# Two-layer head over 5120 features: another order of the last joins, and the first loads all issued by one engine

### Which function is being tuned?

```python
out1 = white_features @ w_in.T + b_in
out2 = black_features @ w_in.T + b_in
x = clip(concatenate([out1, out2], axis=1), 0, 1)
x = clip(x @ w_h1.T + b_h1, 0, 1)
x = clip(x @ w_h2.T + b_h2, 0, 1)
return x @ w_out.T + b_out
```

### What does the change do?

Three edits. VectorE joins c12 as soon as u_sum is there and TensorE is through with the last Strassen pair; the part of c21 is formed after that join, and no longer before it. The wait for q7 alone goes, as the wait for the whole pair stands ahead of it now. The second half of white of the first tile is issued by SyncE, between the first piece and black; it was issued by ScalarE beside the first. The warm-up matmuls are 32 and not 34.

```diff
-WARM_UP_MATMULS = 34
+WARM_UP_MATMULS = 32
...
         @block.sync
         def _(sp):
-            for part in (0, 2):
+            for part in range(3):
                 cols = FIRST_PARTS[part]
                 sp.dma_start(raw[0][:, cols], pair_dram[0, :, cols]).then_inc(first_loaded[part], 16)
...
         @block.scalar
         def _(act):
-            act.dma_start(raw[0][:, WHITE_1], pair_dram[0, :, WHITE_1]).then_inc(first_loaded[1], 16)
-
...
             dve.wait_ge(joined_sums, 1)
             dve.tensor_tensor(u_sum, q5[:, :], v_sum, ALU.add).then_inc(joined_sums, 1)
-            dve.wait_ge(last_sums_used, 3)
-            dve.tensor_tensor(c21_part, q7[:, :], v_sum, ALU.subtract).then_inc(joined_sums, 1)
             dve.wait_ge(pairs_used, last_s + 1)
             dve.wait_ge(joined_sums, 2)
             join(0, u_sum)
+            dve.tensor_tensor(c21_part, q7[:, :], v_sum, ALU.subtract).then_inc(joined_sums, 1)
             dve.wait_ge(joined_sums, 3)
             join(3, c21_part)
...
-                    if bank in (q5, q6, q7):
+                    if bank in (q5, q6):
                         end.then_inc(last_sums_used, 1)
```

### Where does the old version spend its time?

How to read it: one execution, slowest core, us unless ns; L and a number is a source line. 1 busy time by engine, 2 the same in 40 slices (tenths; PEclk the granted TensorE clock), 3 DMA queues, 4 the chain that set the end, 5 groups by cost and what they waited for, 6 DMA issues and landing times.

```text
span 114.7 us, 1343 instructions
## 1 busy us (share of the span) xinstructions
PE 110.1 (96%) x531; PEld 90.6 (79%) x531; DVE 103.1 (90%) x101; ACT 64.1 (56%) x64; POOL 0.2 (0%) x4
## 2 busy tenths in 40 slices
PE   7799999999999999999999999999999999998981
PEld 7688888888888888888888888888888888886850
DVE  0567899999999999999999999999999999999952
ACT  4448874599932998059707950993199139231000
POOL 0000000000000000000000000000000000000000
PEclk9999999999999999999999999999999999999999
DMA  2999999999769683996839394857780000000000
GB/s 67 409 371 411 420 427 427 416 439 414 304 229 425 275 304 159 332 418 207 361 103 393 82 393 114 351 157 300 204 301 0 0 0 0 0 0 6 0 0 1
DMA packets 4342, 26.44 MB, mean 230 GB/s; under 512 B 748, under 2 KB 1008, under 8 KB 2416
## 3 DMA queue, kind: packets, MB, share of 16 engines
q1 hardware_dynamic: 4192, 26.22, 59.2%
q10 hardware_dynamic: 144, 0.13, 0.4%
HBM read 26.35 MB, written 0.00 MB: 230 GB/s over the span
## 4 chain that ended last, share of the span: by engine, by line
PE 90%; DVE 3%; DMA 3%; issue 1%; ACT 0%; DVEq 0%
PE x_acc L387 61%; PE q L426 16%; PE x_acc L426 12%; DMA raw<-features 3%; DVE x_acc L344 1%; PE q L518 1%; DVE sums L356 1%; DVE sums L353 1%; PE q L530 0%; ACT hi L214 0%; PE q L533 0%; DVE y L378 0%; DVE h_act L376 0%; DVE h_act L374 0%; DVE sums L358 0%
## 5 line engine op out<-in xcount | busy, mean ns | idle before, releaser
L266 DVE TENSOR_TENSOR lo<-raw,hi 128x2560 fp32r<-128x2560 f32 (+6 forms) x38 | 53.4, 1434 | 2.6 <-ACT hi L214 2.3
L214 ACT ACTIVATE hi<-raw 128x1280 fp32r<-128x1280 f32 (+5 forms) x45 | 43.8, 1031 | 7.0 <-DMA raw<-features 7.0
L387 PE MATMUL x_acc<-lo,hi 128*128 128x512 f32 x104 | 32.7, 390 | 0.0
L387 PE MATMUL x_acc<-hi 128*128 128x512 f32 (+1 forms) x106 | 28.7, 387 | 1.0 <-ACT hi L214 0.6
L387 PE MATMUL x_acc<-hi,lo 128*128 128x512 f32 x104 | 29.1, 389 | 0.0
L387 PEld LDWEIGHTS x_acc<-hi 128*128 128x128 f32 x106 | 19.6, 188 | 5.4 <-DVE hi L270 0.8
L250 ACT ACTIVATE hi<-sums 128x1280 fp32r<-128x1280 f32 x7 | 8.9, 1277 | 26.6 <-DVE sums L322 26.6
L387 PEld LDWEIGHTS x_acc<-lo,hi 128*128 128x128 f32 x104 | 19.5, 188 | 4.2 <-DVE lo L266 0.2
L387 PEld LDWEIGHTS x_acc<-hi,lo 128*128 128x128 f32 x104 | 19.5, 188 | 4.0
L338 DVE TENSOR_TENSOR lo<-sums,hi 128x2560 fp32r<-128x2560 f32 x7 | 19.7, 2819 | 0.2 <-ACT hi L252 0.2
L426 PE MATMUL q<-hi,lo 128*128 128x512 f32 x28 | 8.9, 389 | 0.0
(11 more groups left out here) (36 smaller groups left out, 47.0 us busy)
## 6 DMA issues: line engine op xcount, KB each, us to landing
raw<-features SPq DMA_DIRECT2D x15, 1280.0 KB, 5.5
raw<-features SPq DMA_DIRECT2D x9, 640.0 KB, 9.9
raw<-features SPq DMA_DIRECT2D x2, 256.0 KB, 3.5
par<-params SPq DMA_DIRECT2D x1, 131.0 KB, 5.5
raw<-features ACTq DMA_DIRECT2D x1, 128.0 KB, 3.3
h_bias<-bias_rows SPq DMA_DIRECT2D x2, 0.5 KB
y_bias<-bias_rows SPq DMA_DIRECT2D x1, 0.0 KB
out<-y SPq DMA_DIRECT2D x1, 2.0 KB
```

Of the source, the lines that this page charges most:

```text
L214: act.activation(hi[s][:, cols], raw[r][:, cols], ACT.Copy).then_inc(signal, 1)
L266: dve.tensor_tensor(lo[s][:, cols], raw[r][:, cols], hi[s][:, cols].bitcast(F32), ALU.subtract).then_inc(signal, n)
L387: return pe.matmul(x_acc[b][:, cols], w_part[s][:, at(t, slice(half * P, (half + 1) * P))], x_part[s][:, at(t, x_cols)], start=start, stop ...
```

### How long did it take before?

| | before |
|---|---|
| time, median of 3 (lowest to highest) | 116.46 us (116.42 to 116.65) |
| the profiled execution: its time, its span | 116.51 us, 114.7 us |
| TensorE matmul (PE) busy | 110.1 us (96%) |
| VectorE (DVE) busy | 103.1 us (90%) |
| ScalarE (ACT) busy | 64.1 us (56%) |
| first piece (256 KB of SyncE's queue), issue to landing | 3.43 us, from 0.73 |
| second half of white (128 KB of ScalarE's queue), issue to landing | 3.3 us, from 0.72 |
| granted clock of TensorE over the span | 1.00 |

### Faster or slower?

Change in run time: +2.0%.

| | before, beside it | after |
|---|---|---|
| time, median of 6 (lowest to highest) | 116.44 us (115.79 to 116.65) | 118.43 us (118.14 to 120.29) |
| ratio of the times | | 1.0203 (95% interval 1.0168 to 1.0238) |
| profiled execution: its time, its span | 116.51, 114.7 us | 118.14, 116.3 us |

What follows compares the result with a forecast made beforehand. The prediction took TensorE to be held by VectorE's joins at the end, and the first work to wait for the first piece. It summed 116.46 - 0.20 (tail) - 0.05 (start) = 116.2 us, range 115.85 to 116.5.

Steps and rivals of the forecast that it cites:

- later tiles stand behind the same bytes and have slack: At the start, the tiles after the first were to lose nothing by the new load order; no cost in the sum.
- The first piece: At the start, it was to land 0.1 to 0.3 us earlier without ScalarE's transfer beside it; 0.05 us of gain counted.
- The warm-up: At the start, warm-up matmuls were to end before the first data is usable, so two fewer cost nothing.
- The joins: At the end, c12's join was to start near 104.15, not 104.58; VectorE then decides, so about 0.2 us gained, not 0.43.
- The range and the chances: Whole kernel: range 115.85 to 116.5 us; faster 0.52, within 0.2% 0.38, slower 0.10.
- The other side: At the start, white's second half lands 0.4 us late and the tail gives nothing: 116.8 us; slower had chance 0.10.

### Why was the prediction wrong?

**The cause of the slowdown.** All of the loss comes from the load part of the change, the first tile's second half of white issued by SyncE between the first piece and black. Alone it made the kernel 3.5% slower (120.36 us); 32 warm-up matmuls alone measured 0.9978 of the time before (0.9947 to 1.0009), and the join order alone 1.0008 (0.9974 to 1.0042). What came late is the tile behind the first one: before, its load was issued at 1.66 us and landed at 6.37; after, it was issued at 2.12 and landed at 8.80. TensorE, which went on to this tile at 7.63 us without a gap before, had to wait for it and started on it at 9.70 us: 2.07 us, and 0.2 us more within the tile. The end of the kernel gave back 0.6 us of that, as a gap of TensorE ahead of the last joined banks closed by itself when all came later, and the spans of the two traced executions differ by 1.6 us. The median time went from 116.44 to 118.43 us.

**The step that failed: "later tiles stand behind the same bytes and have slack".** The prediction took the arrival of the tiles behind the first as given by the bytes ahead of them, 640 KB in either kernel, and so put the cost of their later issue at nothing. The bytes were the same and the slack was there (ScalarE had the tile's first high part at 7.23 us, TensorE took it at 7.63), but the transfers did not keep their pace: between 4 and 5 us the DMA engines moved 164 GB/s instead of 429. And a tile is there only when the slowest of the 16 DMA engines is through: the first of them was 0.3 us later than before, the median one 1.0 us, the last one 2.4 us. That a load's semaphore counts 16 engines that finish independently, and that only the full count means that all has landed, is stated in the Trainium skill, "DMA: Bandwidth & Descriptors", section "Why a DMA increments its semaphore by 16 and not by 1"; the trace agrees, since ScalarE started on the tile 0.01 us after the sixteenth engine.

**How far the cause is settled.** Each landing was read in one traced execution of its kernel. A later issue of the tiles behind the first is enough for the late landing: in the kernel before, with those issues moved from 1.66 to 2.02 us and nothing else changed, the tile landed at 8.50 us and the kernel took 117.81 us, against 116.37 us beside it (ratio 1.0084, 1.0040 to 1.0128). That is 1.0 to 1.4 us of the 2.0. With the whole of white in the first piece, all by SyncE, the tile landed at 6.45 us in its old slot (116.39 us) and at 8.59 us when issued 0.37 us later (117.66 us). So the late landing needs neither the single queue nor the third piece. But the slot of that tile is not the whole: in the changed kernel, with that tile issued at 1.60 us by ScalarE, it still landed at 8.16 us, black with it at 8.32, and the kernel took 120.43 us. There the tile was also in another queue than the loads around it, and the two are not separated. And holding back SyncE's issues between 3.5 and 6.2 us in the changed kernel healed nothing (8.76 us). Nor is it the loading of code: in none of the eleven traces does the instruction queue move more than 40 bytes in the first 16 us. How a shift of 0.4 us in the issues delays the landing by 2 us stays open.

The Trainium skill, "DMA: Bandwidth & Descriptors", section "Rules for kernel authors", says of spreading loads over the issuing engines that it does not add bandwidth and "only saves sequencer issue time". The first half agrees with the kernel that put all of white in one piece on SyncE and lost nothing (1.0003); the second is what the change gave away, and here a slot 0.46 us later cost more than its own length.

**The clock of TensorE, missing from the prediction.** The late tile has a second price in some executions. With the load part alone, TensorE stood 1.93 us ahead of that tile, and the granted clock then fell to 0.50 (1.2 GHz) from 10.6 to 14.0 us; 7 products were started from 11 to 14 us instead of 14, about 1.6 us. That is why that part alone (120.36 us) is slower than the whole change. The clock fell in the same way after waits of 1.74 us (the changed kernel with SyncE's later issues held back) and 2.42 us (with the tile issued by ScalarE). In the profiled execution of the change the wait was 1.50 us and the clock stayed at 1.00; two others of its six executions had a mean granted clock of 0.986 and 0.981 and took 120.29 and 119.87 us. The two warm-up matmuls less are not shown to decide between the two: with the whole change, 32 matmuls and SyncE's later issues held back, three of the executions had 0.980 to 0.986 and one 1.000 (119.58 to 120.35 us against 118.08).

**The first piece: right in direction, too small, and worth nothing.** It was forecast to land 0.1 to 0.3 us earlier without ScalarE's transfer beside it, and the second half of white near 4.4 us. The first piece landed 0.7 us earlier, at 3.47 us, and the second half of white at 3.80. TensorE began its first product at 4.09 us and not at 4.74, though its first four products then took 1.20 us and not 0.72. All of it was lost in the wait for the next tile.

**The warm-up.** The prediction said that the warm-up matmuls end before the first data is usable. After the change they end at 4.34 us, behind the start of the first product at 4.09, so that this reason no longer held; it did no harm that could be seen, as TensorE waited for the next tile anyway.

**The joins.** The steps of VectorE were read rightly. It was forecast that the join of bank c12 would no longer wait behind the part of c21, and that VectorE, not TensorE, would then hold the end, for a gain of 0.2 us. With this part alone, c12's join starts 0.79 us after the start of its sum u_sum and not 1.20, and TensorE had no gap from 102 to 110 us (busy 8.00 us against 7.66), while the eight clamps ran in one row, so that VectorE holds the end as forecast. From the start of v_sum, the first of VectorE's last sums, to the seventh clamp were 7.21 us before and 7.0 us with this part alone, which is the forecast 0.2 us. The time did not show it: 1.0008, from 0.9974 to 1.0042, neither confirms 0.2 us (0.9983) nor excludes it. The gap that the prediction read was moreover that of one execution: with the old order and 32 warm-up matmuls, the 24 products of the last pair took 5.68 us, against 6.08 in the profiled execution of before; with the new order alone they took 5.63, and 5.44 in the changed kernel. In the changed kernel TensorE runs so much later that the old order has hardly a gap either (5.47 us with the load part alone), so the new order gives next to nothing there. The same gap hides small losses at the start: in the kernel with all of white in one piece, TensorE was three products (0.7 us) behind the kernel before at 15 us, and its span was 114.8 us against 114.7.

**The range and the chances.** The other side was priced at 116.8 us, by white's second half landing late. That piece came early, and the price that mattered, of the next tile, was not in the sum at all.

### What carries over to other kernels?

When the order of loads at the start is changed, follow the first tile that nothing is reordered for, and take its landing from the slowest DMA engine: here it had 0.4 us of slack and landed 2.4 us later, for a shift of 0.46 us in its issue. A gain in the landing of the first piece is worth nothing if the tile behind it sets when TensorE becomes dense. Time the parts of a combined change one by one: of these three, two did nothing that could be measured, and the third made the whole loss. Where another engine makes the bottleneck wait at the end, a change of some tenths of a microsecond at the start need not show in the time.

### What was not expected of the hardware?

- Early in the kernel the transfers have holes that depend on when loads are issued. In the six kernels in which the tile behind the first straggled, the last of the 16 engines landed it at 8.2 to 9.3 us, 2.5 to 3.2 us behind the first of them; in the five others all 16 were through within 0.6 to 0.9 us. After the change nine packets that started between 3.4 and 4.3 us (seven of 5 KB, two of 2 KB) took 0.8 to 1.0 us each, where a packet of 5 KB took 0.2 us in the median. Slow packets alone are no sign of a late tile: the kernel before has six of 5 KB, from 5.3 to 6.0 us, that took 0.6 to 1.0 us.
- The lag of the slow engines stays: the tiles behind landed at 10.36, 11.92 and 13.51 us after the change against 8.78, 10.33 and 11.92 before, one tile later for good.
- TensorE's pace rose at different times in kernels with the same warm-up. The 34 warm-up matmuls of before took 3.35 us and were followed by four first products in 0.72 us; in three other kernels with 34 (all of white in one piece; the kernel before with later tiles; black by ScalarE) they took 3.79 us and the four products about 1.20 us. The granted clock column says 1.00 in all of them, so the pace was read from the matmuls. In the kernel with black by ScalarE the slow pace held until about 9 us and is part of why its traced execution took 118.37 us with the tile on time. The Trainium skill, "TensorE: Matmul & The Clock Gate", section "Part 1: The HAM clock gate (the "warmup" mystery)", says that the moment of the rise is not tied to the start of the kernel and differs from execution to execution, by about 0.5 us either way. These rows, each from one execution of another kernel, agree that it moves, but by more than that: before, the pace was full with the first product at 4.74 us, and with black by ScalarE it was slow until about 9 us.
